# Final norm, gate scores, stores and expert-weight loads placed inside the dense FFN's loop of a graph-network and MoE layer

**Trace summary.** How to read it: one execution, slowest core, us unless ns; L and a number is a source line. 1 busy time by engine, 2 the same in 40 slices (tenths; PEclk the granted TensorE clock), 3 DMA queues, 4 the chain that set the end, 5 groups by cost and what they waited for, 6 DMA issues and landing times. The chain is left out here.

```text
span 2998.1 us, 46499 instructions
## 1 busy us (share of the span) xinstructions
PE 2366.3 (79%) x9899; PEld 1833.4 (61%) x9900; DVE 1753.8 (58%) x2355; ACT 1165.6 (39%) x2551; POOL 1360.0 (45%) x1617
## 2 busy tenths in 40 slices
PE   1997777777777777613999999769999846899998
PEld 1655555554555545412767777558888745788887
DVE  6656667676767667697777777662333317322222
ACT  0223223232333333203999999643333321233332
POOL 2017777777777777601444444230000000477776
PEclk9997777878787777856999999999999956999999
DMA  6229999999999999902888888620000170244444
GB/s 136 94 104 331 340 340 339 343 339 341 339 338 343 335 339 341 302 0 71 251 252 253 253 252 254 201 73 15 17 21 17 45 248 27 49 71 70 71 72 60
DMA packets 457342, 576.31 MB, mean 192 GB/s; under 512 B 51267, under 2 KB 390805, under 8 KB 457191
## 3 DMA queue, kind: packets, MB, share of 16 engines
q0 software_dynamic: 88624, 248.91, 28.1%
q1 hardware_dynamic: 258735, 218.07, 24.0%
q10 hardware_dynamic: 109959, 109.07, 10.4%
HBM read 425.17 MB, written 150.71 MB: 192 GB/s over the span
## 5 line engine op out<-in xcount | busy, mean ns | idle before, releaser
L560 POOL DMA_INDIRECT x_or_keys<-kv_table,k_stage x832 | 789.5, 949 | 257.9 <-issue 231.7
L696 PE MATMUL q_ps<-r,onehotT 128*128 x1664 | 568.7, 502 | 103.5 <-ACT onehotT L628 102.3
L963 PE MATMUL sum_ps<-v_rows,onehot_v 128*128 128x264 f32 x1984 | 474.0, 392 | 59.7 <-ACT onehot_v L899 55.1
L696 PEld LDWEIGHTS q_ps<-r,onehotT 128*128 128x128 f32 x1664 | 398.5, 251 | 188.5 <-issue 120.5
L963 PEld LDWEIGHTS sum_ps<-v_rows,onehot_v 128*128 128x128 f32 x1984 | 362.7, 190 | 170.7 <-ACT onehot_v L899 101.1
L579 DVE TENSOR_TENSOR x_or_keys<-x_or_keys,ep_ps 128x1024 f32<-128x1024 f32 x208 | 253.5, 1219 | 252.1 <-DMA x_or_keys<-kv_table,k_stage 248.7
L894 ACT ACTIVATE far_v<-iota_row,place_v 128x128 bf16<-128x128 f32 x992 | 314.0, 387 | 48.2 <-POOL place_v L912 27.8
L925 DVE TENSOR_TENSOR v_rows<-v_rows 128x1024 f32<-128x1024 f32 x248 | 303.2, 1223 | 37.1 <-DMA v_rows<-v_by_step 23.4
L634 ACT COPY k_stage<-src 128x4 int32 x204 | 39.4, 193 | 707.6 <-DVE x_or_keys L579 692.3
L586 DVE TENSOR_TENSOR x_or_keys<-x_or_keys,q_ps 128x1024 f32<-128x1024 f32 x208 | 252.6, 1214 | 70.3 <-PE q_ps L696 68.5
L680 PE MATMUL ep_ps<-we,ef 128*128 128x64 f32 x832 | 156.8, 318 | 158.1 <-DVE x_or_keys L579 142.9
(11 more groups left out here) (265 smaller groups left out, 2877.9 us busy)
## 6 DMA issues: line engine op xcount, KB each, us to landing
v_rows<-v_by_step SPq DMA_DIRECT2D x248, 512.0 KB, 4.4
v_by_step<-x_or_keys ACTq DMA_DIRECT2D x208, 512.0 KB
ef<-in_ef_t SPq DMA_DIRECT2D x832, 32.0 KB
x_or_keys<-kv_table,k_stage POOLq DMA_INDIRECT x832
kv_table<-x_or_keys SPq DMA_DIRECT2D x50, 256.0 KB, 2.0
expert_w<-in_E SPq DMA_DIRECT2D x2, 4096.0 KB, 19.6
out<-r SPq DMA_DIRECT2D x1, 6528.0 KB, 23.3
x_or_keys<-in_x SPq DMA_DIRECT2D x1, 6400.0 KB, 27.3
```

Source lines behind the costliest of these rows:

```text
L560: nc.gpsimd.indirect_dma_start(out=k[:, p, s, :], out_offset=None, in_=a.kv_d, in_offset=bass.IndirectOffsetOnAxis(ap=stage[:, p, s:s + 1] ...
L696: last = nc.tensor.matmul(q_ps[p % 2][:, s * D:(s + 1) * D], onehotT[:, p % 2, s, :], g.q[:, bass.ds(win, 1), :].rearrange("p o d -> p (o ...
L963: last = nc.tensor.matmul(sum_ps[r][:, 0:ACC], onehot[:, r, s, :], v[:, r, s, :], start=(s == 0), stop=(s == UNIT - 1))
```

**Timings so far.**

| what | value |
|---|---|
| median of three runs | 2997.42 us (2995.81 to 2998.89) |
| the profiled execution: its time, its span | 2999.88 us, 2998.1 us |
| dense FFN, PE's matmuls | about 2024 to 2384 us |
| FFN in the stretch 2050 to 2300 us: PE busy, granted PE clock, DMA share | 50.00 of every 50 us, 1.00, 0.05 to 0.07 |
| same stretch: ACT busy, DVE busy | 15.7 to 19.1 us and 15.9 to 17.7 us of every 50 |
| 2420 to 2440 us (routing): busy on PE, DVE, ACT; DMA share | 0, 0, 0 us; 1.07 |
| 2460 to 2480 us (routing): PE busy, granted PE clock | 20.00 of 20 us, 0.50 |
| span's share of PE, DVE, ACT | 79%, 58%, 39% |

**Computes.**

```python
D, FF, E, H = 256, 1024, 8, 512          # 6250 nodes, 100000 edges; fp32
h0 = _layernorm(x)
x1 = h0 + alpha * edge_attention(_layernorm(h0, g1, b1), src, dst, edge_attr, ew)   # before the change's place
xn = _layernorm(x1, ln2_g, ln2_b)
x2 = x + x1 + beta * (gelu(xn @ W1 + b1) @ W2 + b2)          # the dense FFN; x is the layer's input
xf = _layernorm(x2)                                          # the final norm: no gain, no bias
gate_scores = xf @ Wg + bg                                   # [6250, 8]
_, idx = top_k(gate_scores, 2)
y = gelu(einsum('td,edh->teh', xf, E1) + eb1) @ E2 + eb2     # of the two chosen experts only
out = x2 + y[:, idx].sum()
```

**Change tried.** The routing phase loses its norm, transposes, gate matmuls and row stores. They go into the FFN's loop: trip `i` of the loop makes the statistics of pair `i` into a variance, scales, normalises, stores and transposes pair `i - 1`, and multiplies pair `i - 2` by Wg; x2 of pair `i - 1` is stored too. `xg`, `xgT` and `gate_ps` have one buffer each, and the transposes use the PSUM tile `tp` of the loop. The loads of the experts' weights are issued by ACT ahead of its first trip. The weights' tiles are allocated before the FFN, and Wg is loaded in the phase ahead of it.

```diff
 # ffn_phase, SyncE
+            def store(i):
+                sp.wait_ge(xg_ready, i + 1)
+                sp.dma_start(xn_w[:, bass.ds(i * 2, 2), :], xg[:]).then_inc(xg_out, 16)
+            def store_x2(i):
+                sp.wait_ge(y_done, i + 2)
+                sp.dma_start(out_w[:, bass.ds(i * 2, 2), :], g.acc[:, bass.ds(i * 2, 2), 0:D]).then_inc(y_out, 16)
...
+            with sp.Fori(1, HALF) as i:
+                load(i)
+                store_x2(i - 1)
+                store(i - 1)
 # ffn_phase, VectorE
+            def variance(i):
...
+            def scale(i):
+                dve.wait_ge(root_ready, i + 1)
+                nc.vector.reciprocal(g.mv2[:, 0, bass.ds(i * 2, 2)], tmp[:, 2, bass.ds(i * 2, 2)]).then_inc(recip, 1)
...
+            def take_xgT(i):
+                dve.wait_ge(xg_turned, i + 1)
+                dve.wait_ge(gate_ready, i + 1)
+                nc.vector.tensor_copy(xgT[:].rearrange("p c n -> p (c n)"), tp[:]).then_inc(xgT_ready, 1)
+            def take_gates(i):
+                dve.wait_ge(gate_ready, i + 2)
+                nc.vector.tensor_copy(g.gs[:, bass.ds(i * 2, 2), :],
+                                      gate_ps[:].rearrange("p (s e) -> p s e", s=2)).then_inc(gs_ready, 1)
-            def trip(i, last_trip):
+            def trip(i, first_trips, last_trip):
                 if not last_trip:
                     dve.wait_ge(turned, i + 1)
                     norm(i + 1)
                     gain(i + 1)
+                if first_trips != 0:
+                    scale(i - 1)
+                if first_trips is None:
+                    take_gates(i - 2)
                 for s in range(2):
                     dve.wait_ge(y_ready, i * 2 + s + 3)
...
                 nc.vector.tensor_tensor(x1, x1, xs[:], ALU.add).then_inc(y_done, 1)
+                if first_trips != 0:
+                    take_xgT(i - 1)
                 dve.wait_ge(y_done, i + 2)
                 for s in range(2):
                     nc.vector.bn_stats(...)
+                variance(i)
-            dve.wait_ge(stats, WINDOWS)
-            variances(nc, link, st, tmp, var_ready)
-            dve.wait_ge(root_ready, 1)
-            scales(nc, link, tmp, g.mv2, mv_ready)
+            scale(LAST)
+            take_gates(LAST - 1)
+            take_xgT(LAST)
+            take_gates(LAST)
 # ffn_phase, ScalarE (hidden(i) is the gelu of before)
+            def final_norm(i):
+                act.wait_ge(var_ready, i + 1)
+                v = tmp[:, 2, bass.ds(i * 2, 2)]
+                nc.scalar.activation(v, v, ACT.Sqrt).then_inc(root_ready, 1)
+                act.wait_ge(mv_ready, i + 1)
+                act.wait_ge(xg_turned, i)
+                act.wait_ge(xg_out, i * 16)
+                for s in range(2):
+                    w = i * 2 + s
+                    last = nc.scalar.activation(xg[:, s:s + 1, :], g.acc[:, bass.ds(w, 1), 0:D], ACT.Identity,
+                                                bias=g.mv2[:, 1, bass.ds(w, 1)], scale=g.mv2[:, 0, bass.ds(w, 1)])
+                last.then_inc(xg_ready, 1)
+            act.dma_start(g.w1[:]..., a.E1...).then_inc(weights_in, 16)
+            act.dma_start(g.w2[:]..., a.E2...).then_inc(weights_in, 16)
+            act.dma_start(g.b1[:], a.eb1...).then_inc(weights_in, 16)
+            act.dma_start(g.b2[:]..., bcast(a.eb2, [P, EXPERTS * D])).then_inc(weights_in, 16)
             act.sem_inc(h_act, HR)
+            hidden(0)
+            hidden(1)
+            final_norm(0)
+            with act.Fori(2, HALF) as i:
+                hidden(i)
+                final_norm(i - 1)
+            final_norm(LAST)
+            act.wait_ge(weights_in, 64)
 # ffn_phase, TensorE
+            def turn_final(i):
+                pe.wait_ge(xg_ready, i + 1)
+                pe.wait_ge(xgT_ready, i + 1)
+                for c in range(KC):
+                    for s in range(2):
+                        last = nc.tensor.transpose(tp[:, ...], xg[:, s, c * P:(c + 1) * P], g.ident[:])
+                last.then_inc(xg_turned, 1)
+            def gates(i):
+                pe.wait_ge(xgT_ready, i + 2)
+                pe.wait_ge(gs_ready, i)
+                for s in range(2):
+                    for c in range(KC):
+                        last = nc.tensor.matmul(gate_ps[:, s * EXPERTS:(s + 1) * EXPERTS], xgT[:, c, s * P:(s + 1) * P],
+                                                g.wg[:, c, :], start=(c == 0), stop=(c == KC - 1))
+                last.then_inc(gate_ready, 1)
-            def trip(i, last_trip):
+            def trip(i, first_trips, last_trip):
                 (up)
                 if not last_trip:
                     turn(i + 1)
+                if first_trips is None:
+                    gates(i - 2)
                 (down)
+                if first_trips != 0:
+                    turn_final(i - 1)
...
+            gates(LAST - 1)
+            turn_final(LAST)
+            gates(LAST)
 # route_phase: loads of Wg and of the experts' weights, store of x2, norm_pair, store, take_xT,
 # take_gates, turn and gates are taken out; the load of bg, the constants and all from L1419 on stay
-            dve.wait_ge(gs_ready, WINDOWS // 2 + 2)
-            dve.wait_ge(w_in, 32)
+            dve.wait_ge(w_in, 16)
             dve.wait_ge(consts, 5)
             link(nc.vector.tensor_scalar(before[:], g.iota_row[:], iota_p[:], None, ALU.is_gt))
```

More of the change, by code:

```diff
@@ L1021, in _ @@
             sp.dma_start(beta[:], bcast(a.beta, [P, 1])).then_inc(ffn_in, 16)
+            sp.dma_start(g.wg[:], a.Wg.rearrange("(c p) n -> p c n", p=P)).then_inc(ffn_in, 16)
             pairs(sp, load, 0)
-            sp.wait_ge(ffn_in, 112)
+            sp.wait_ge(ffn_in, 128)
         @block.gpsimd
@@ L1149, in ffn_phase @@
         st, tmp = t.sb("st_f", [P, WINDOWS, 6]), t.sb("tmp_f", [P, 3, WINDOWS])
+        xg = t.sb("xg", [P, 2, D])
+        xgT = t.sb("xgT", [P, KC, 2 * P])
         tp = t.ps("tp_f", [P, 512])
+        gate_ps = t.ps("gate_ps", [P, 2 * EXPERTS])
         h_ps = [t.ps(f"h_ps{u}", [P, 512]) for u in range(HR)]
@@ L1153, in ffn_phase @@
         x_in = t.sem("ff_x_in")
-        chain, xn_ready, turned, xT_ready = t.sem("ff_chain"), t.sem("ff_xn"), t.sem("ff_turned"), t.sem("ff_xT")
+        xn_ready, turned, xT_ready = t.sem("ff_xn"), t.sem("ff_turned"), t.sem("ff_xT")
         h_ready, h_act, y_ready = t.sem("ff_h"), t.sem("ff_h_act"), t.sem("ff_y")
@@ L1157, in ffn_phase, with load @@
         var_ready, root_ready, mv_ready = t.sem("ff_var"), t.sem("ff_root"), t.sem("ff_mv")
+        parts, recip = t.sem("ff_parts"), t.sem("ff_recip")
+        xg_ready, xg_turned, xgT_ready, xg_out = t.sem("ff_xg"), t.sem("ff_xg_turned"), t.sem("ff_xgT"), t.sem("ff_xg_out")
+        gate_ready, gs_ready = t.sem("ff_gate"), t.sem("ff_gs")
         block = ctx.enter_context(nc.Block())
         x_w = a.x.rearrange("(w p) d -> p w d", p=P)
+        xn_w = a.xn_d.rearrange("(w p) d -> p w d", p=P)
+        out_w = a.out.rearrange("(w p) d -> p w d", p=P)
+        weights_in, y_out = t.sem("ff_weights_in"), t.sem("ff_y_out")
+        LAST = HALF - 1
         @block.sync
         def _(sp):
-            sp.sem_inc(y_done, 1)
-            with sp.Fori(0, HALF) as i:
+            def load(i):
                 sp.wait_ge(y_done, i + 1)
                 sp.dma_start(xs[:], x_w[:, bass.ds(i * 2, 2), :]).then_inc(x_in, 16)
+            def store(i):
[4 more added lines that the diff above has]
+                sp.dma_start(out_w[:, bass.ds(i * 2, 2), :], g.acc[:, bass.ds(i * 2, 2), 0:D]).then_inc(y_out, 16)
+            sp.sem_inc(y_done, 1)
+            load(0)
+            sp.dma_start(out_w[:, WINDOWS, :], g.acc[:, WINDOWS, 0:D]).then_inc(y_out, 16)
+            with sp.Fori(1, HALF) as i:
+                load(i)
+                store_x2(i - 1)
+                store(i - 1)
+            store_x2(LAST)
+            store(LAST)
+            sp.wait_ge(xg_out, HALF * 16)
+            sp.wait_ge(y_out, HALF * 16 + 16)
         @block.vector
         def _(dve):
[L1171 to L1176, removed]
             def norm(n):
@@ L1191, in gain @@
                 last.then_inc(xT_ready, 1)
-            def trip(i, last_trip):
+            def variance(i):
+                two = st[:, bass.ds(i * 2, 2), :]
+                me, ve, mo, vo = two[:, :, 1], two[:, :, 2], two[:, :, 4], two[:, :, 5]
+                s, d, v = (tmp[:, n, bass.ds(i * 2, 2)] for n in range(3))
+                dve.wait_ge(stats, i * 2 + 2)
+                nc.vector.tensor_tensor(s, me, mo, ALU.add).then_inc(parts, 1)
+                nc.vector.tensor_tensor(d, me, mo, ALU.subtract).then_inc(parts, 1)
+                nc.vector.tensor_tensor(v, ve, vo, ALU.add).then_inc(parts, 1)
+                dve.wait_ge(parts, i * 5 + 3)
+                nc.vector.tensor_scalar(v, v, 1.0 / D, EPS, ALU.mult, ALU.add).then_inc(parts, 1)
+                nc.vector.tensor_tensor(d, d, d, ALU.mult).then_inc(parts, 1)
```

(103 more changed lines are left out.)

**Forecast.** It took PE, always busy at full clock, to bound the FFN loop, and routing to idle behind transfers, then walk 25 pairs at half clock. Sum: 2997.4 - 96 + 39 + 21 = 2961 us, range 2942 to 2984.

**Outcome.** Change in run time: -1.6%.

The changed kernel takes 2951.6 us (median; 2951.46 to 2953.59) against 2998.15 us (2995.81 to 3003.24) before: a ratio of 0.9844, 95% interval 0.9827 to 0.9861. That is 46.5 us faster.

The account below looks back on a forecast made before the run.

Parts of the forecast that it names:

- the gap between the FFN and routing: From the last down to DVE's first routing operation: 112.4 us before, an estimated 16 us stay, a gain of 96 us.
- what remains of the gap: Between FFN and routing: last pair's chain, end of phase and load of bg, estimated at 16 us from single operations.
- PE's added work: In each FFN trip: four transposes 0.62 us and eight gate passes 1.0 us; 39 us over 24 trips.
- That ACT and DVE have room for their new work: In the FFN loop: both busy under 20 of 50 us, with about half a trip before PE needs the result.
- The strongest counter-case: FFN loop: root, scale, norm chain ends over 3 us after down; 3.5 us waits, 24 times, give 3045 us; slower overall 0.06.
- that PE would run four blocks ahead while ACT issues the weight loads: At the FFN's start: PE runs four blocks ahead, ACT catches up, so PE loses only about 18 us.
- the 3 us for the clock: At the FFN's start: PE loses some 3 us more because its clock falls while it waits.

**Why the prediction was right, and where a step was wrong.**

The forecast was 2961 us, faster; measured were 2951.6 us against 2998.15 us.

**The main cause, as forecast, is the gap between the FFN and routing.** From the end of the FFN's last down to DVE's first routing operation the kernel took 112.4 us and now takes 12.9 us. With only the loads and x2's stores moved out of routing that gap was 71.1 us: 41.3 us of it had been one wait behind transfers (DVE sat 41.92 us in one piece), and 58.2 us were the walk of norm, transposes and gates through 25 pairs, with PE always busy at a granted clock of 0.50. The wait was for ACT's buffers: SyncE could not issue the stores that free them while its earlier issues held it, the longest of them, a small store behind x2's 6528 KB, for 18.13 us. The changed kernel removes both. For the walk it pays 30.2 us in the FFN's loop, where PE does the same work at granted clock 1.00: that is 28 us gained, and the kernel with only the loads and stores moved is indeed 28.7 us slower than the changed one (2980.3 against 2951.6 us). For the other 41.3 us it pays 25.2 us at the start of the FFN. The forecast took 16 us for what remains of the gap; it is 12.9 us.

**PE's added work was the right term, sized too high.** The prediction charged 1.62 us for each of 24 trips, 39 us. The trip grew from 14.25 to 15.58 us, 1.33 us, and the loop by 30.2 us. Two things were off. First, four transposes are busy for 0.60 us, but the next matmul starts 0.43 us after the first of them, as busy times of neighbours on PE overlap in these rows; the distance from start to start in the timeline is the price, and busy time divided by the count (0.155 us for a transpose) is above it (0.11 us). The eight gate passes cost 0.81 us by that measure instead of 1.0. "Down" takes 0.08 us longer behind them. Second, of the new work, 23 trips' worth lies ahead of the last down, not 24: 23 x 1.33 = 30.6 us.

**That ACT and DVE have room for their new work was right.** PE is busy 50.00 of 50 us in the loop at granted clock 1.00. ACT writes the normed rows 3.9 us before PE needs them, and DVE the next pair's 1.2 us before; the second margin is the thin one. The strongest counter-case, PE waiting for ACT's and DVE's chain in each trip, did not come.

**The step that failed: that PE would run four blocks ahead while ACT issues the weight loads.** "Up" writes eight blocks through four PSUM buffers, which ACT's gelu empties. The prediction let ACT begin its gelus some 22 us late, took off what PE could do ahead and what ACT catches up, and so let PE lose 18 us there and 3 us more to its clock. PE could not start at all: it waited 26.38 us for the semaphore increment that hands it the four free buffers, which stands behind the four issues in ACT's program. These held ACT for 28.3 us, where 26 us were taken from SyncE's issues in routing. The start grew by 25.2 us instead of 21. Even with the increment moved ahead of the issues, down began only 1.2 us earlier (37.0 instead of 38.2 us after the FFN's first norm): PE did its four blocks near half clock in 6.38 us, waited 21.00 us for ACT, and did the other four near half clock again in 6.35 us. Running ahead is worth that little here. In the changed kernel the 3 us for the clock were no extra: its first up takes 9.65 us, as in the kernel before, where it also starts at half clock. Only in the one run in which PE did run ahead do they appear, as 12.7 us for that up against 9.65.

**The misses partly cancel.** Against the prediction, the loop came out 9 us better and the gap 3 us better, the start 4 us worse. That makes about 8 us, which is most of the 9.4 us between forecast and measured time. That the start's error lay the other way than the two others brought the total nearer, and that was luck.

**What the change left on the table.** With the four loads put back into routing the kernel took 2928.6 us, and with SyncE issuing them at the start of the FFN 2926.3 us (two runs of it), 23 and 25 us faster than the change. So the traffic beside the FFN costs nothing that these runs show, and the two places differ by no more than the scatter; the cost is that an engine on the critical path issues. The Trainium skill says in "DMA: Bandwidth & Descriptors", section "Issuing engines are not separate DMA queues", that DMAs of all issuing engines run on the same 16 DMA engines, and that the time to initiate one is usually small beside the DMA itself. The first half agrees with the trace: the DMA share is 1.01 with ACT issuing ahead of the FFN and 1.05 with SyncE issuing in routing. The second is not so here: the four issues held ACT for 28.3 us, and the windows show the transfer filling the DMA engines for those same 28 us.

**What to carry to other kernels.**

In this loop, which PE bounds, the moved work cost its PE time, start to start (1.24 of the 1.33 us a trip), and little else, as ACT and DVE were done 1.2 us or more before PE needed their new results. Compare that price with what the work costs where it stands, waits and lower clock included. Before large loads are put ahead of a loop, look at how long their issues hold the engine that makes them (28.3 us here), and give them to one that has nothing to do. Look also at which semaphore increments stand behind them in that engine's program.

**What the runs showed of the hardware that was not expected.**

- How long an issue held its engine depended on what was ahead of it. The same 128 KB store of zeros held SyncE for 18.13 us in the kernel before, right behind the weight loads and the 6528 KB store of x2, and for 0.43 us with the loads in routing but x2 already stored. A 16 KB load of biases behind 8 MB of weights held its engine for 14.9 to 15.9 us in all six kernels. That load is scattered over single numbers; no run separates how much of its time is its own and how much is the queue's.
- PE was busy 20.00 of 20 us in the routing walk and kept a granted clock of 0.50 there, in the kernel before and with only the loads moved; the same transposes and gate matmuls placed between the FFN's long matmuls run at 1.00. So the 58.2 us of the walk became 30.2 us of the loop. Why the clock stayed low in the walk is not settled by these runs.
